# The queries of a cross-attention are made inside the stage of keys and values

## The chip, the cores and the metric

The kernel runs on one core of a Trainium2 chip. The time is the device time of one execution in microseconds (us). It is compared as the median of several executions. One profiled execution gives the trace, with a span a little shorter than its own time.

The engines are TensorE (PE; PEld are its weight loads), VectorE (DVE), ScalarE (ACT), GpSimd (POOL) and SyncE (SP), which here only issues DMAs. A DMA issued by SyncE or ScalarE is shown as SPq or ACTq.

## The reference, cut to what matters

Two blocks follow each other; the change touches the attention of the first. Its input is x (16 x 56 tokens, 256 columns) and a context of 16 x 1500 rows.

```python
h = layernorm(x)
q = (h @ Wq + bq) / sqrt(16)             # all 896 tokens against all 24000 keys, 16 heads of 16
k, v = split(ctx @ Wkv + bkv)
q = fq_sym(q, axis=-1)                   # s = max(|q|)/127 over a token's head; round(q/s)*s
k = fq_sym(k, axis=-1)                   # the same for each key's head
v = fq_sym(v, axis=2)                    # one scale for a column over all keys
p = fq_unsigned(softmax(q @ k.T))        # scale from the row's maximum
x = x + (p @ v) @ Wp + bp
```

A mixture of experts, a second attention that is a running sum, and a second mixture of experts follow.

## The kernel before, in words

The program is a row of stages with a barrier of all engines between them: queries (L233 to L340), keys_and_values (from L425), attention, and an epilogue with the experts. Within a stage each engine has its own program, written out by hand, and engines wait for one another by semaphores. There is no planner: the order on an engine is the order in the code.

**Stage of the queries.** 8 tiles of 112 tokens. VectorE makes the norm (LayerNorm.on_dve, ScalarE only the square root), TensorE transposes the normed tokens with 16 transposes (L217), VectorE copies them to hT, TensorE projects them with Wq (L229), VectorE adds the bias, scales by 1/4, and quantises: maximum of each group of 16 columns (L300), scale, reciprocal, product (L304), rounding (L305). It then splits a query into four bf16 parts: the integers, and high, middle and low part of the integers times their scale. TensorE turns the parts with 64 transposes (L280), VectorE copies them out of PSUM, and one DMA stores them as q_rows in DRAM (1024 rows of 896 tokens). The scales go to q_scale in DRAM. The stage uses 8 banks of PSUM and memory of its own.

**Stage of keys and values.** The context has 24000 rows. A tile is 125 rows, a step n is 4 tiles (500 rows), so there are NGEN = 48 steps; a half (n, p) is two tiles. On each engine:

- SyncE loads the context of a step into one of three buffers (load_ctx), stores the values of every second step, and from step 31 on loads the first keys of the attention.
- TensorE projects a tile with one bf16 matmul for the key bias (three rows, L569) and four fp32 matmuls of 256 columns (L571, key and value, two halves of the depth). Between the halves it turns the split keys of step n - 3 (L588, 8 transposes a tile into one of two banks, taken by turn_free) and computes the first head's scores of step n - 4 in seven pieces of 128 queries against 500 keys (L616, two banks, taken by s_free). These need q0, the integers of the first head's queries, three times one under another.
- VectorE takes, for each half m = 2n + p, the largest magnitude of each key's head (L772), the scale (L778), the reciprocal (L784) and the product (L788), rounds the half before it (L690, gives kr_ready), releases the bank (k_free) and reduces the values (L719, waits for v_biased) and the pieces (L704).
- GpSimd, in each step: add_bias on the values (L833, waits for v_kept), scaling of the rounded keys (L858, waits for kr_ready), low part of the step before (L845), the rest after the high part (L863), and scale_parts (L824 to L827).
- ScalarE copies the values out of PSUM (L889), makes the high and middle parts (L933, L937), copies turned keys (L905) and issues their store (L913). values_kept(n, 1) at the end of its step gives v_free, v_kept and cx_free. The scales of every twelve steps are turned too: turn_scales on TensorE (L605, three tiles) and copy_scales on ScalarE, at n = 14, 26 and 38.

Before its first matmul TensorE waits for q0 (three small loads from q_rows), for the bias (nine small operations of VectorE, L746 to L754, which split the key bias into three bf16 rows) and for the weights.

**Attention.** It reads q_rows, k_rows, v_raw and q_scale. Its key buffers k1 and k2, its e_home and others are allocated for both stages; the stage of keys and values keeps its context, weights and values in e_home.

## Time and profile before

| | |
|---|---|
| median of 3 executions | 5015.03 us (5010.8 to 5016.0) |
| profiled execution | 5015.38 us, span 5013.5 us |
| PE busy | 4772.9 us, 95% |
| DVE busy | 4098.5 us, 82% |
| ACT busy | 3914.2 us, 78% |
| POOL busy | 3674.2 us, 73% |
| granted TensorE clock, mean | 0.975 |

The page also shows the span in 40 slices of 125 us. A digit is the busy share in tenths, PEclk the granted clock in tenths of full speed (2.4 GHz):

```profile
PE   4999999999999999999999999999999999887979
DVE  5888888989989898989898998999898989673242
ACT  0555558999999999999999999999999999881110
POOL 1777777888888888888888888888888888761000
PEclk7999998999999999999999999999999999998989
```

The first slice holds the queries and the start of keys and values, the next five the rest of keys and values, the bulk the attention. Only the first slice has a low TensorE share and a low clock.

### The profile page before, as it was taken

How to read it: one execution, taken by the hardware profiler on the slowest of the kernel's cores; microseconds unless marked ns; L12 is line 12 of the kernel's file. 1: busy time of each engine (PE TensorE's matmuls, PEld its weight loads, DVE VectorE, ACT ScalarE, POOL GpSimd, SP SyncE). 2: the span in 40 equal slices, each digit the busy share in tenths (PEclk: the TensorE clock that was granted, in tenths of full speed). 3: DMA queues.
4: the chain of work that ended last, by engine and by line, in shares of the span. 5: the costliest groups of instructions: out<-in, count | busy, mean ns of one | idle time of the engine just before them, and what ended most of it. 6: DMA issues, size and time to landing. Idle time of an engine off the chain costs nothing. (4 is left out here: it accounts for less than half of the span.)

```text
span 5013.5 us, 167294 instructions
## 1 busy us (share of the span) xinstructions
PE 4772.9 (95%) x53759; PEld 2021.5 (40%) x53759; DVE 4098.5 (82%) x7048; ACT 3914.2 (78%) x6650; POOL 3674.2 (73%) x3914
## 2 busy tenths in 40 slices
PE   4999999999999999999999999999999999887979
PEld 3666653333333333333333333333333333224645
DVE  5888888989989898989898998999898989673242
ACT  0555558999999999999999999999999999881110
POOL 1777777888888888888888888888888888761000
PEclk7999998999999999999999999999999999998989
DMA  2555551111111111111111111111111111432000
GB/s 65 149 157 160 168 153 45 32 32 33 30 30 36 31 31 32 31 31 33 33 30 34 32 30 30 33 34 31 32 31 31 33 33 48 140 113 85 35 1 8
DMA packets 222962, 270.06 MB, mean 54 GB/s; under 512 B 34299, under 2 KB 202899, under 8 KB 221379
## 3 DMA queue, kind: packets, MB, share of 16 engines
q1 hardware_dynamic: 168771, 205.60, 14.9%
q10 hardware_dynamic: 53376, 53.76, 3.4%
q8 instruction: 490, 8.03, 0.7%
q14 instruction: 325, 2.66, 0.2%
HBM read 174.76 MB, written 82.97 MB: 51 GB/s over the span
## 5 line engine op out<-in xcount | busy, mean ns | idle before, releaser
L1484 ACT ACTIVATE e_home<-ps_sweep,sk 125x448 f32<-125x448 f32 x6144 | 3500.7, 633 | 220.2 <-ACTq L1483 116.7
L1515 DVE TENSOR_REDUCE unit_max<-ps_sweep 128x1 f32<-128x500 f32 x5040 | 3034.4, 671 | 262.9 <-DVEq L1514 247.9
L1709 POOL TENSOR_SCALAR r<-e_home 125x896 f32<-125x896 f32 x2976 | 2783.7, 950 | 587.3 <-POOLq L1708 524.2
L1220 PE MATMUL ps_sweep<-q,k 54*128 54x448 bf16 x5760 | 1864.6, 354 | 9.0 <-ACT e_home L1484 1.5
L1275 PE MATMUL ps_av<-e_home,zt 126*17 126x224 f32 x24576 | 1706.7, 353 | 1.0 <-issue 0.9
L1251 PE MATMUL ps_sweep<-k,q 48*128 48x500 bf16 x5040 | 1554.2, 378 | 14.7 <-PEq L1250 11.7
L1270 PE MATMUL ps_av<-r,vt 125*16 125x224 f16 x12288 | 852.2, 267 | 23.9 <-PEq L1261 14.2
L1251 PEld LDWEIGHTS ps_sweep<-k,q 48*128 48x128 bf16 x5040 | 316.9, 94 | 1054.4 <-issue 1049.2
L1220 PEld LDWEIGHTS ps_sweep<-q,k 54*128 54x128 bf16 x5760 | 530.3, 93 | 519.9 <-issue 409.5
L1275 PEld LDWEIGHTS ps_av<-e_home,zt 126*17 126x17 f32 x24576 | 626.8, 96 | 2.9 <-issue 2.3
L1270 PEld LDWEIGHTS ps_av<-r,vt 125*16 125x16 f16 x12288 | 299.7, 85 | 713.9 <-issue 713.4
L1868 ACT ACTIVATE gate<-ps_sweep 128x448 f32<-128x448 f32 (+1 forms) x74 | 40.2, 543 | 326.9 <-ACTq L1867 326.8
L704 DVE TENSOR_REDUCE unit_max<-ps_first 128x1 f32<-128x500 f32 x322 | 210.7, 670 | 77.3 <-DVEq L703 76.4
L1808 PE MATMUL ps_sweep<-hT,gu_w 128*128 128x448 f32 (+1 forms) x592 | 257.1, 558 | 3.4 <-PEq L1846 3.4
L571 PE MATMUL ps_k<-e_home 128*125 128x256 f32 x768 | 253.4, 412 | 0.0
L1879 DVE TENSOR_TENSOR weighted<-ps_sweep,gate 128x448 f32<-128x448 f32 (+1 forms) x74 | 46.2, 625 | 241.5 <-DVEq L1878 241.5
L571 PE MATMUL ps_v<-e_home 128*125 128x256 f32 x768 | 233.8, 387 | 0.0
L420 POOL TENSOR_SCALAR vt<-vr 125x192 f16<-125x192 f32 x256 | 229.2, 895 | 0.4 <-POOLq L102 0.4
L905 ACT ACTIVATE krows<-ps_krows 128x1000 bf16<-128x1000 bf16 x192 | 184.1, 1006 | 38.2 <-ACTq L904 38.2
L414 POOL TENSOR_TENSOR vr<-vr,v_inv 125x192 f32<-125x192 f32 x256 | 154.3, 603 | 9.7 <-POOLq L412 9.4
L571 PEld LDWEIGHTS ps_v<-e_home 128*125 128x125 f32 x768 | 147.7, 192 | 23.2
L1808 PEld LDWEIGHTS ps_sweep<-hT,gu_w 128*128 128x128 f32 (+1 forms) x592 | 112.5, 194 | 88.9 <-issue 84.5
(257 smaller groups left out, 2887.5 us busy)
## 6 DMA issues: line engine op xcount, KB each, us to landing
k_rows<-krows ACTq DMA_DIRECT2D x48, 1000.0 KB, 6.5
k<-k_rows SPq DMA_DIRECT2D x408, 93.8 KB
k<-k_rows SPq DMA_DIRECT2D x120, 281.2 KB
e_home<-in_ctxT SPq DMA_DIRECT2D x48, 500.0 KB, 4.1
vr<-v_raw SPq DMA_DIRECT2D x128, 187.5 KB
cb<-in_ctxT SPq DMA_DIRECT2D x16, 1500.0 KB, 6.4
v_raw<-e_home SPq DMA_DIRECT2D x12, 1000.0 KB
v_raw<-vb SPq DMA_DIRECT2D x12, 1000.0 KB
```

The costliest lines, as they stand in the source:

```text
L420: pool_done(pool.tensor_scalar(x[:, tiles, :], vr[:, tiles, :], ROUND, ROUND, ALU.add, ALU.subtract))
L571: last = [pe.matmul(ps[:, i, :], cx[u][:, c, tile], wkv[:, c, lo:lo + DIM], start=(c == 0 and lo > 0), stop=(c == NC - 1)) for ps, lo in h ...
L704: top = dve.tensor_reduce(unit_max[:, b, n:n + 1], first_bank(n, b)[:, 0:GK], axis=AX.X, op=ALU.max)
L905: copied = act.activation(rows[u][:, :, i * KT:(i + 1) * KT], pst[copied_turns.next()][:, :, 0:KT], ACT.Copy)
L1220: pe.matmul(score_bank(i, g, False)[:, 0:HALF], k2[u][:, i * KT:i * KT + P], q2[y][:, g * HALF:(g + 1) * HALF], start=True, stop=True, til ...
L1251: pe.matmul(ps[:, 0:SB], q1[y][rows, b * QB:(b + 1) * QB], k1[u][rows, at * SB:(at + 1) * SB], start=True, stop=True, tile_position=(ROWS1 ...
L1270: pe.matmul(psav[c:c + HDIM, lo:hi], vt[u][:, i + s, :], words[:, g, 2 * lo:2 * hi:2], start=False, stop=False, skip_group_check=True, til ...
L1275: last = pe.matmul(psav[c:c + WIDE, lo:hi], zt[u][0:ONES_ROW + 1, i + s, :], e[(i + s) % SLOTS][0:ONES_ROW + 1, g, lo:hi], start=False, st ...
L1484: act.activation(e[i % SLOTS][0:KT, g, :], score_bank(i, g, both)[0:KT, 0:HALF], ACT.Exp, scale=sk[u][:, i:i + 1]).then_inc(e_wrote, 1)
L1515: top = dve.tensor_reduce(unit_max[:, b, j * NPIECE + at:j * NPIECE + at + 1], ps[:, 0:SB], axis=AX.X, op=ALU.max)
L1709: pool.tensor_scalar(r[i % SLOTS][:, :, :], e[i % SLOTS][0:KT, :, :], 1.0, HALFWORD, ALU.mult, ALU.add)\
L1808: last = pe.matmul(ps[0:n, 0:HALF], ffn.gu_w[:, x, at:at + n], hT[:, c, g * HALF:(g + 1) * HALF], start=(c == 0), stop=(c == NC - 1))
```

## The change

The stage of the queries is removed. Its work stands in the stage of keys and values:

- **SyncE** loads the key bias and the query bias first, then the weights and context, Wq between them. It stores the query scales after step 5 and loads them back as sq after step 8. The three loads of q0 are gone.
- **VectorE** makes the bias rows for both biases at once (512 columns), then the whole norm, then begins step 0. Ahead of m = 4 it makes the query scales (query_scales), ahead of m = 5 the integers and a threefold copy of the first head's (query_ints), ahead of m = 7 it copies q0.
- **TensorE** transposes the normed tokens after the half (0, 1), projects the queries after the half (1, 0), with their bias as a matmul, turns the first head's integers after (3, 0), and turns two of the eight blocks of q_rows in each of the steps 8, 9, 10 and 12.
- **ScalarE** copies hT in step 0, copies the queries out of PSUM with the factor 1/4 in step 1, makes the high and middle parts ahead of steps 5 and 6, and in steps 8, 9, 10 and 12 copies two blocks each and issues their stores, ahead of values_kept(n, 1).
- **GpSimd** multiplies the integers by the scales ahead of step 2, subtracts ahead of steps 4 and 6, and sets the pads of the key buffers ahead of step 26 instead of before step 0.
- **Memory**: the queries lie where the scales' second parts and turned rows lie later (t_home), q_parts, Wq, the turned rows and scales where the attention's keys lie later (k_home, one tensor for k1 and k2), the PSUM of the projection in the four banks of turned keys and pieces, v_wide in hT.

The core of the diff:

```diff
+QTURNS = (8, 9, 10, 12)
-    def queries():
...
-    stage(queries)
...
+            sp.dma_start(bk[:, 0:DIM], bcast(t["L0_xattn_bkv"][0:DIM], PARTS)).then_inc(bk_landed, 16)
+            sp.dma_start(bk[:, DIM:], bcast(t["L0_xattn_bq"], PARTS)).then_inc(bk_landed, 16)
             sp.dma_start(wkv[:, :, :], halves_of(t["L0_xattn_Wkv"])).then_inc(wkv_landed, 16)
             load_ctx(0)
+            sp.dma_start(wq, halves_of(t["L0_xattn_Wq"])).then_inc(wq_landed, 16)
...
-                sp.dma_start(q0[i * HDIM:(i + 1) * HDIM, :], q_rows[0:HDIM, :]).then_inc(q0_landed, 16)
...
+            def project_queries():
+                pe.wait_ge(wq_landed, 16).then_inc(wq_landed, -16)
+                pe.wait_ge(hT_ready, 1).then_inc(hT_ready, -1)
+                for i in range(NTT):
+                    pe.matmul(psp[:, i, :], ones[:, 0:TT], bias[:, DIM:], start=True, stop=False)
+                    for c in range(NC):
+                        last = pe.matmul(psp[:, i, :], hT[:, c, i * TT:(i + 1) * TT], wq[:, c, :], start=False,
+                                         stop=(c == NC - 1))
+                last.then_inc(q_ready, 1)
+            def turn_queries(b):
+                if b == 0:
+                    pe.wait_ge(ql_ready, 1).then_inc(ql_ready, -1)
+                ps = pst[turned.next()].rearrange("p b k -> p (b k)")
+                pe.wait_ge(turn_free, 1).then_inc(turn_free, -1)
+                for i in range(NTT):
+                    last = pe.transpose(ps[:, i * TT:(i + 1) * TT], q_parts[:, i * NROWS + b * P:i * NROWS + (b + 1) * P],
+                                        ident_b[0:TT, 0:TT])
+                last.then_inc(rows_full, 1)
...
-            pe.wait_ge(q0_landed, 48).then_inc(q0_landed, -48)
...
             for n in range(NGEN):
                 piece = pieces(n - 4)
+                if n == 4:
+                    pe.wait_ge(q0_ready, 1).then_inc(q0_ready, -1)
                 for p in range(2):
                     project(n, p, piece)
                     turn(n - 3, 2 * p, piece)
+                    if (n, p) == (0, 1):
+                        pe.wait_ge(h_ready, 1).then_inc(h_ready, -1)
+                        transpose_tokens(h, ps_q).then_inc(h_turned, 1)
+                    if (n, p) == (1, 0):
+                        project_queries()
+                    if (n, p) == (3, 0):
+                        turn_first_queries()
+                if n in QTURNS:
+                    for b in range(2):
+                        turn_queries(QTURNS.index(n) * 2 + b)
...
+            def query_scales():
+                dve.wait_ge(q_kept, 1).then_inc(q_kept, -1)
+                dve.sem_inc(s_free, 2)
+                dve_done(dve.tensor_reduce(q_amax, q_groups(), axis=AX.X, op=ALU.max, apply_absolute_value=True))
+                dve_done(dve.tensor_scalar(q_sc, q_amax, 1.0 / QMAX, TINY, ALU.mult, ALU.max))
+                dve.sem_inc(sc_ready, 1)
+                dve_done(dve.reciprocal(q_amax, q_sc))
...
             dve_done(dve.memset(v_tops[:, 0, :], 0.0))
             dve.sem_inc(k_free, 2)
-            dve.sem_inc(s_free, 2)
+            dve.wait_ge(x_landed, 16).then_inc(x_landed, -16)
+            norm.on_dve().then_inc(h_ready, 1)
...
+                if m == 4:
+                    query_scales()
+                if m == 5:
+                    query_ints()
+                if m == 7:
+                    dve.wait_ge(q0_made, 1).then_inc(q0_made, -1)
+                    dve_done(dve.tensor_copy(q0[:, :], q0_turned))
+                    dve.sem_inc(s_free, 1)
+                    dve.sem_inc(q0_ready, 1)
                 maximum(n - 4, 4 * p)
...
+                if n == 2:
+                    pool.wait_ge(ints_ready, 1).then_inc(ints_ready, -1)
+                    pool.tensor_tensor(q_groups(), q_part(0), per_group(q_sc), ALU.mult).then_inc(qv_ready, 1)
+                if n == 4:
+                    pool.wait_ge(qh_ready, 1).then_inc(qh_ready, -1)
+                    pool.tensor_tensor(q_groups(), q_groups(), q_part(1), ALU.subtract).then_inc(qr_ready, 1)
+                if n == 6:
+                    pool.wait_ge(qm_ready, 1).then_inc(qm_ready, -1)
+                    pool.tensor_tensor(q_part(3), q_groups(), q_part(2), ALU.subtract).then_inc(ql_ready, 1)
...
                 add_bias(n)
...
+            def copy_queries(b):
+                u = b % 2
+                if b >= 2:
+                    act.wait_ge(q_stored[u], 16).then_inc(q_stored[u], -16)
+                act.wait_ge(rows_full, 1).then_inc(rows_full, -1)
+                act.activation(q_rows_sb[u], pst[copied_turns.next()].rearrange("p b k -> p (b k)")[:, 0:TOK], ACT.Copy)\
+                   .then_inc(q_copied, 1)
+                act.wait_ge(q_copied, 1).then_inc(q_copied, -1)
+                act.sem_inc(turn_free, 1)
+                act.dma_start(q_rows[b * P:(b + 1) * P, :], q_rows_sb[u]).then_inc(q_stored[u], 16)
```

## Rows read from the trace of the kernel before

**Rows 1.** Busy time by stretch: stretch, length, busy (instructions) by engine, clock, DMA share, GB/s.
```profile
40.00:60.00 20.00, 4.47 (x49) 4.50 (x50) 17.28 (x48) 0.00 (x0) 0.00 (x0) 0.50 0.00 0
200.00:300.00 100.00, 97.13 (x554) 63.84 (x553) 78.83 (x141) 52.85 (x60) 73.67 (x60) 0.98 0.54 160
```
**Rows 2.** Timeline, stage of the queries: start, us, engine, line, op, out<-in, count, idle before.
```profile
6.74 2.71 DVE L197 BATCH_NORM_STATS2 ln_statsq<-resid 112x6 f32<-112x256 f32 x8 [4.75 <-DVEq L170]
...
15.49 3.22 PE L217 MATMUL ps_q<-ident,h 112*128 112x112 f32 x16 [15.49 <-PEq L269]
...
33.88 2.29 DVE L300 TENSOR_REDUCE q_amax<-q 112x128 f32<-112x2048 f32 x1 [0.15 <-DVEq L98]
...
37.88 2.29 DVE L304 TENSOR_TENSOR q<-q,q_amax 112x2048 f32<-112x2048 f32 x1
```
**Rows 3.** Timeline, start of keys and values: bias chain, first matmul, two later tiles.
```profile
73.84 0.28 DVE L746 CAST kparts<-bk 3x256 bf16<-3x256 f32 x1 [11.88 <-DVEq L745]
...
77.23 0.47 DVE L754 SCALAR_TENSOR_TENSOR k_bias<-kparts,ident,k_bias 3x256 bf16<-3x256 bf16 x1
...
81.70 0.44 PE L569 MATMUL ps_k<-k_bias,k_ones 3*125 3x256 bf16 x1 [20.79 <-PEq L564]
...
88.61 0.32 PE L569 MATMUL ps_k<-k_bias,k_ones 3*125 3x256 bf16 x1
...
90.78 0.32 PE L569 MATMUL ps_k<-k_bias,k_ones 3*125 3x256 bf16 x1
```
**Rows 4.** Timeline, VectorE and GpSimd in steps 0 to 2.
```profile
97.08 0.69 DVE L772 TENSOR_REDUCE k_amax<-ps_k 125x32 f32<-125x512 f32 x1 [1.82 <-DVEq L771]
99.52 0.69 DVE L788 TENSOR_TENSOR k_scaled<-ps_k,k_inv 125x512 f32<-125x512 f32 x1
...
99.29 2.01 POOL L858 TENSOR_TENSOR e_home<-kparts,k_scale 125x1024 f32<-125x1024 bf16 x1 [2.82 <-POOLq L857]
...
111.87 2.01 POOL L858 TENSOR_TENSOR kq<-kparts,k_scale 125x1024 f32<-125x1024 bf16 x1 [1.88 <-POOLq L844]
...
120.83 2.35 POOL L833 TENSOR_TENSOR vb<-vb,bv 125x1024 f32<-125x1024 f32 x1 [0.27 <-POOLq L830]
124.93 2.01 POOL L858 TENSOR_TENSOR e_home<-kparts,k_scale 125x1024 f32<-125x1024 bf16 x1 [1.76 <-POOLq L844]
```
**Rows 5.** Timeline, step 4: TensorE's first maxima matmul and GpSimd's scaling op.
```profile
132.06 0.57 PE L616 MATMUL ps_first<-krows,q 48*128 48x500 bf16 x1 [3.54 <-PEq L615]
...
154.07 2.01 POOL L858 TENSOR_TENSOR e_home<-kparts,k_scale 125x1024 f32<-125x1024 bf16 x1 [2.63 <-POOLq L844]
```
**Rows 6.** Groups by line and shape, 150 to 700 us: count, busy, mean ns, idle before.
```profile
L845 POOL TENSOR_TENSOR kparts<-krest,kparts 125x1024 bf16<-125x1024 f32 x40 | 85.1, 2128 | 0.0
...
L588 PE MATMUL ps_krows<-ident_b,kparts 125*128 125x125 bf16 x1296 | 99.4, 219 | 0.0
```
**Rows 7.** Timeline, steps 14 and 15: scales turned, copied, and GpSimd behind them.
```profile
278.14 0.51 PE L605 MATMUL ps_krows<-ident_b,t_parts 125*128 125x125 bf16 x6 [0.43 <-PEq L602]
279.14 0.51 PE L605 MATMUL ps_krows<-ident_b,t_parts 125*128 125x125 bf16 x6 [0.49 <-PEq L602]
...
281.80 0.80 ACT L921 ACTIVATE t_rows_sb<-ps_krows 128x750 bf16<-128x750 bf16 x1 [0.27 <-ACTq L920]
...
283.10 2.35 POOL L833 TENSOR_TENSOR vb<-vb,bv 125x1024 f32<-125x1024 f32 x1 [2.02 <-POOLq L830]
290.96 2.01 POOL L858 TENSOR_TENSOR e_home<-kparts,k_scale 125x1024 f32<-125x1024 bf16 x1 [5.51 <-POOLq L844]
```
**Rows 8.** Busy time by stretch, for the granted clock (the number after POOL's).
```profile
15.00:17.00 2.00, 1.51 (x8) 1.54 (x9) 0.35 (x2) 0.00 (x0) 0.00 (x0) 1.00 0.00 0
...
82.00:84.00 2.00, 2.00 (x6) 1.55 (x6) 0.00 (x0) 0.00 (x0) 0.00 (x0) 0.50 0.00 0
...
282.00:284.00 2.00, 2.00 (x6) 1.62 (x5) 0.00 (x0) 1.45 (x2) 0.90 (x1) 0.50 0.72 236
```
**Rows 9.** Timeline, VectorE in step 2.
```profile
102.97 1.88 DVE L778 TENSOR_SCALAR k_scale<-k_amax 125x32 f32<-125x32 f32 x1
```

More of the change, by code:

```diff
@@ L568, in project @@
                         tile = slice((2 * p + i) * KT, (2 * p + i + 1) * KT)
-                        pe.matmul(psk[m % 2][:, i, :], ones[:, :], bias[:, :], start=True, stop=False)
+                        pe.matmul(psk[m % 2][:, i, :], ones[:, :], bias[:, 0:DIM], start=True, stop=False)
                         for c in range(NC):
@@ L849, in pool_program @@
             pool.memset(less[:, QUAD - 3:QUAD - 2], -1.0)
-            for u in range(2):
-                pool_done(pool.memset(k2[u][:, CK:], 0.0))
-                pool_done(pool.memset(k1[u][ROWS1:, CK:], 0.0))
             pool.wait_ge(bv_landed, 16).then_inc(bv_landed, -16)
@@ L961, in act_program @@
                     mid_part(n - 2)
+                if n == 1:
+                    keep_queries()
                 if in_stage(n):
```

229 lines of the change are left out of this document (106 added, 123 removed).

## The prediction

> **What bounds the kernel now.** I read the busy time in stretches first. From 40 to 60 us TensorE is busy 4.5 of 20 us and the granted clock is 0.50; this is the stage of the queries, in which the other engines are nearly idle beside VectorE. From 200 to 300 us, in the stage of keys and values, TensorE is busy 97.1 of 100 us [rows 1]. The timeline shows why the first stage is slow: it is one chain (load, norm, transpose, projection, quantisation, split into parts, transpose, store), each link on one engine [rows 2]. The next stage's first matmul starts at 81.70 [rows 3], so whatever the chain of queries costs stands ahead of everything. The stage of keys and values then runs in 48 steps. Its rhythm has two loops of nearly one length. GpSimd's: the scaling op of one step to that of the next takes 12.6 to 13.1 us, and GpSimd's idle time before it is 1.8 us or more each time (its own path through VectorE and back) [rows 4, 5]. TensorE's: two halves of two tiles of 2.17 us each [rows 3], four tiles of turned keys and seven matmuls for the first maxima, which makes 97% busy [rows 1]. So in this stage extra time on GpSimd and extra time on TensorE both count, but not twice where they fall into the same step. What comes after this stage is not touched, and I let it shift as a whole.
>
> **What the start gains.** The stage of the queries goes, and with it the barrier, the store of q_rows and the loads of q0 behind it. TensorE can begin when the bias is ready. x is loaded first and VectorE starts on it at 6.74 us [rows 2]; the two small loads of the key and query bias are issued right behind x, and I let them land with it, at 6.8. (Bounds: about 3 us earlier if they land on their own; 3 later if they share the queues with the weights behind them.) The bias chain of nine operations takes 77.70 - 73.84 = 3.9 us at 256 columns [rows 3]; at 512 I add 1.5 (bounds 0 and 3.9) and 0.2 for the memset behind it: first matmul at 12.4 us instead of 81.7. A rigid shift would be 69.3 us. x, the weights of keys and values and the first context tile are 1.9 MB; at the pace of x, 0.9 MB in the 6 us up to 6.74, they are there at 12 to 13 us, beside the bias, and I take no extra for them.
>
> **What the start gives back.** I follow the chain to the first step that has its counterpart in the trace, GpSimd's scaling op of step 2, at 124.93 before [rows 4]. VectorE, after the bias, does the whole norm: 6.74 to 15.49 is 8.75 us [rows 2], so 21.15. TensorE has made its two first halves by then (12.4 + 2 x 4.35 = 21.1, beside it). The 16 transposes take 3.2 us [rows 2]: 24.4. The third half (1,0) comes next, 4.35: 28.7, and hides ScalarE's copy of hT. The projection of the queries: 8 tiles, each one bias matmul and two fp32 ones, where a tile of keys and values has one bias and four and takes 2.17 [rows 3]; so between 1.09 and 1.6, I take 1.2, 8 x 1.2 = 9.6: 38.3. (The same work took 8.8 us before without a bias matmul, partly at half clock.) The half (1,1), 4.35: 42.7; ScalarE's four copies of the queries have 512 columns each, under 0.8 us by a copy of 750 [rows 7], and lie beside it. VectorE's step for that half, 97.08 to 100.21 [rows 4], is 3.1 with 0.2 of handover: 46.0. query_scales stands ahead of the next step and holds its k_free; the same three operations took 33.88 to 37.88 = 4.0 us [rows 2]: 50.0. From a key maximum to GpSimd's scaling op is 99.29 - 97.08 = 2.2 [rows 4]: 52.2. GpSimd's own step up to its next bias add is 120.83 - 111.87 = 8.95 [rows 4]: 61.2. Ahead of that add now stands the product of 2048 columns, twice the 1024 of the 2.01 us op [rows 4], 4.0: 65.2. From the add to the scaling op 124.93 - 120.83 = 4.1: 69.3. The shift left at this point is 124.93 - 69.3 = 55.6 us; 13.7 of the rigid 69.3 are given back. query_ints (3.7 us for its two large ops, 37.88 on in the old stage) lies behind the scales of step 2 and ends near 58, before GpSimd wants it at 61.2. The first queries' transposes and q0's copy lie in TensorE's and VectorE's wait for GpSimd. In step 4 TensorE already waited 3.54 us for the first kept rows [rows 5], and that wait hangs on the same GpSimd chain, so it only moves.
>
> **What the later insertions cost.** GpSimd has two more operations of 2048 columns, at steps 4 and 6, of the kind of its 1024-column subtractions of 2.13 us [rows 6]: 4.25 each. At step 4 GpSimd's idle before the scaling op was 2.63, 0.75 above the 1.88 of step 1 [rows 4, 5], so 3.5; at step 6 all of it, 4.25. Both ends: 0 if GpSimd's idle quarter took them, 4.25 each. What waits behind them: the bias add, VectorE's maximum of the values, k_free, and so TensorE. ScalarE's two casts of 2048 columns at steps 5 and 6 (at most 2.2 us each at the pace of 0.80 us for 750 columns [rows 7]) fall where TensorE waits on GpSimd. The moved memsets of the key pads (four of 0.1 us with waits, about 1 us) are at step 26, where GpSimd waits for ScalarE anyway.
>
> **The turns of the queries** at steps 8, 9, 10 and 12: each adds two tiles of eight transposes to TensorE and two copies with a DMA issue each to ScalarE, ahead of the release of v_free and v_kept. The nearest thing in the trace is the turn of the scales at step 14, three tiles in the same place: its first tile starts at 278.14 after a wait of 0.43, so the last tile of keys ended at 277.7; its second starts at 279.14 after a wait of 0.49 for a free bank and takes 0.51 [rows 7]. Two tiles thus end 2.0 us after the last tile of keys. ScalarE's third copy of scales ends at 282.6 and GpSimd's add starts at 283.10 after a wait of 2.02, where 0.27 is usual [rows 4, 7]. My two copies have 896 columns (0.95 each by the same pace) and an issue each, and end about 0.3 us before that: 1.4 late on GpSimd. The larger of the two delays counts: 2.05 x 4 = 8.2. Bounds: the bare transposes, 64 x 0.077 (99.4 us over 1296 of them [rows 6]) = 4.9, and step 14's full price on GpSimd, 2.02 - 0.27 before the add and 5.51 - 1.9 before the scaling op [rows 7], 5.3 each or 21.
>
> **The clock.** After the waits of step 14 the granted clock was 0.50 (1.2 GHz) [rows 8]: one tile of 2.17 us ran at half speed and took some 3.9, so 1.7 us, part of the 5.3. The insertions at steps 4 and 6 make TensorE wait up to 4 us each; the old wait of step 4 had this price already, so I take one 1.7 (ends 0 and 1.7 x 6 = 10). At the start of the program the clock was granted 1.00 (2.4 GHz) from 15 to 17 us, after 15 us without a matmul [rows 8], and I reckon the first halves at full speed. The Trainium skill, TensorE: Matmul & The Clock Gate (Part 1: The HAM clock gate), says that the throttled state is the default and activity releases it; by it the first half would take, as the one from 81.70 to 88.61 [rows 3], some 2.5 us longer, end past the norm, and the time would be 2.5 us longer. This trace's start is against it, the restart at 81.70 (0.50 from 82 to 84 [rows 8]) is for it; the sum goes without.
>
> One more rule is weighed and left out of the sum. A VectorE op that usually takes 0.20 us took 1.88 where it met GpSimd's op of 2.13 us, and ended with it [rows 9]. The Trainium skill, SBUF - State Buffer (Who interferes with whom), says that the port pair of the two is locked for a whole instruction. The new GpSimd operations are twice as long, so each can hold VectorE 4 us instead of 2; as VectorE's next wait is for GpSimd's add behind them, I expect that to lie in the 3.5 and 4.25 already counted.
>
> **Sum.** 55.6 - 3.5 - 4.25 - 8.2 - 1.7 = 38.0 us. The profiled execution took 5015.4 us (span 5013.5), the median is 5015.0: 4977.
>
> **Rivals.**
> A, the insertions hide. GpSimd is idle a quarter of the time and TensorE's waits in steps 3 to 8 take the turns; only the bare transposes count: 55.6 - 4.9 = 51 us, 4964. For it: the idle shares. Against: GpSimd's idle time is all in one place, behind its own add.
> B, a turn costs what step 14 costs, because the waits bring the half clock each time and ScalarE is late: 21 instead of 8.2, 4990. For it: step 14. Against: three tiles and six DMA issues there, two and two here.
> C, the start runs at half clock throughout, as TensorE waits between the early halves: transposes, queries and the two halves of the chain (3.2 + 4.35 + 9.6 + 4.35) double, 21.5 us more, 4999. Against: TensorE has hardly a gap between 12 and 43 us.
> D, slower. The queries shift the phase between TensorE and VectorE, so that each of the steps from 4 to 47 has one wait long enough to halve the clock as in step 14, 1.7 us each: 44 x 1.7 = 75 us, 5052. From 22 such steps on the gain is eaten. Against: from 200 to 300 us, with step 14 in it, TensorE is 97% busy and the clock 0.98 [rows 1].
> Chances: forecast 0.47 (its own range 4969 to 4985), A 0.20, B 0.24, C 0.05, D 0.04. A difference under 0.2% (10 us) can't be told from none: faster 0.93, same 0.03 (the upper tail of C and half-way cases of D), slower 0.04. Range 4960 to 4994, which takes in A, B and the bounds of bias and landing (3 us either way).
>
> **What would show it.** The first matmul of keys and values near 12.4 us; TensorE's query tiles ending near 38; GpSimd's scaling op of step 2 near 69; GpSimd's rhythm 13 us with about 3.5 to 4.5 more at steps 4 and 6 and about 2 more at 8, 9, 10 and 12; the stage's end 38 us earlier and all later stages as long as before. I am wrong if GpSimd's steps 4 and 6 are not longer (A), if steps 8 to 12 are 18 us each (B), if the clock between 20 and 45 us is 0.5 (C), or if the steady steps are longer than 13.3 (D).

## The result and the profile after

The changed kernel takes 5005.0 us (median of 20 executions, 4989.3 to 5017.2) against 5015.0 of the kernel before (20 executions beside it, 5010.0 to 5027.2). The ratio is 0.9981, 95% interval 0.9974 to 0.9988: faster, by 10 us, about the 0.2% that can just be told from no change. The forecast was 38 us, and 5005 lies above its range. The profiled execution took 4989.3 us, 26.1 less than the profiled one of before, and was the shortest of the 20; how far it stands for the others is the subject of three further executions below. Its span is 4988.0 us. Two lines of the slices, as for the kernel before:

```profile
PE   7999999999999999999999999999999999887979
...
PEclk9899989999999999999999999999999999998989
```

The first slice now has TensorE busy 7 tenths, where it had 4, and a clock of 9, where it had 7. But the second slice, 125 to 250 us, has a clock of 8, where it had 9. That slice holds the steps in which the queries are turned (8 to 12), and the insertion of step 6 before them.

The best single measure of a step is the start of GpSimd's scaling op, as in [rows 4, 5, 7]. Before, steps 2, 7, 13, 14 and 15 have it at 124.93 [rows 4], at the two starts below, and at 290.96 [rows 7] and 304.03:

```profile
193.15 2.01 POOL L858 TENSOR_TENSOR kq<-kparts,k_scale 125x1024 f32<-125x1024 bf16 x1 [1.95 <-POOLq L844]
...
272.60 2.01 POOL L858 TENSOR_TENSOR kq<-kparts,k_scale 125x1024 f32<-125x1024 bf16 x1 [1.89 <-POOLq L844]
```

After, steps 7, 13 and 14 (timeline of GpSimd; step 2 is shown further down at 74.91, and step 15 has 288.63):

```profile
152.10 2.01 POOL L874 TENSOR_TENSOR kq<-kparts,k_scale 125x1024 f32<-125x1024 bf16 x1 [2.93 <-POOLq L850]
...
254.39 2.01 POOL L874 TENSOR_TENSOR kq<-kparts,k_scale 125x1024 f32<-125x1024 bf16 x1 [1.97 <-POOLq L850]
275.57 2.01 POOL L874 TENSOR_TENSOR e_home<-kparts,k_scale 125x1024 f32<-125x1024 bf16 x1 [8.13 <-POOLq L850]
```

Subtracting step by step gives how much earlier the kernel after is, in its profiled execution:

| scaling op of step | before | after | earlier by | forecast |
|---|---|---|---|---|
| 2 | 124.93 | 74.91 | 50.0 | 55.6 |
| 7 (insertions behind) | 193.15 | 152.10 | 41.0 | 46.2 |
| 13 (turns behind) | 272.60 | 254.39 | 18.2 | 38.0 |
| 14 | 290.96 | 275.57 | 15.4 | 38.0 |
| 15 | 304.03 | 288.63 | 15.4 | 38.0 |
| 47, the last | 735.92 | 720.43 | 15.5 | 38.0 |

From step 15 on the two kernels keep step to 0.1 us. The turns took 22.8 us where 8.2 were forecast: the largest miss. Of the remaining 10 us of the profiled difference 9.5 lie in the attention, which is the same code. Its first and last exponential (all instructions of that line, minimum/median/maximum ns, first and last start), before and after:

```profile
L1484 ACT ACTIVATE e_home<-ps_sweep,sk x6144: 620/633/803, 776.7 to 4512.6; 125x448 f32<-125x448 f32 x199
```
```profile
L1539 ACT ACTIVATE e_home<-ps_sweep,sk x6144: 622/633/809, 760.9 to 4487.3; 125x448 f32<-125x448 f32 x199
```

That is 3735.9 and 3726.4 us. Four further profiled executions of the same kernel had 3729.6 to 3733.9, so a part of these 9.5 us is chance; one trace of before can't tell how much.

**The start, read closely.** TensorE's rows of after (a pair of 256-column matmuls usually takes 0.59 us), with the last operation of VectorE's norm among them; below them, the busy times from 15 to 17 us:

```profile
13.03 0.44 PE L507 MATMUL ps_k<-k_bias,k_ones 3*125 3x256 bf16 x1 [13.03 <-PEq L502]
13.40 1.22 PE L509 MATMUL ps_k<-e_home 128*125 128x256 f32 x2
...
16.83 0.32 PE L507 MATMUL ps_k<-k_bias,k_ones 3*125 3x256 bf16 x1
...
18.83 2.67 DVE L210 TENSOR_SCALAR t_home<-resid,ln_mvq,ln_stdq 112x256 f32<-112x256 f32 x8 [0.15 <-DVEq L99]
...
22.82 0.59 PE L509 MATMUL ps_v<-e_home 128*125 128x256 f32 x2
23.25 1.70 PE L221 MATMUL ps_q<-ident,t_home 112*128 112x112 f32 x16
```
```profile
15.00:17.00 2.00, 2.00 (x7) 1.30 (x5) 1.43 (x11) 0.17 (x1) 0.00 (x0) 1.00 0.00 0
```

The first matmul comes at 13.03 (forecast 12.4) and the transposes end at 24.9 (forecast 24.4). The projection of the queries starts at 29.21 and TensorE is through with it at 39.5 (forecast 28.7 and 38.3). Up to here the times are right to 1.2 us, but not by the steps of the forecast: the norm ends at 18.83 + 2.67 = 21.50, and the transposes start 1.75 us later, when TensorE is through with its half (0, 1). From 13.03 on TensorE has no gap; its first tile took 16.83 - 13.03 = 3.8 us instead of 2.17. Then VectorE and GpSimd:

```profile
45.19 2.24 DVE L784 TENSOR_SCALAR k_scale<-k_amax 125x32 f32<-125x32 f32 x1
...
56.12 3.32 DVE L734 TENSOR_TENSOR t_home<-t_home,k_home 112x2048 f32<-112x2048 f32 x1
59.58 2.92 DVE L735 TENSOR_SCALAR k_home<-t_home 112x2048 bf16<-112x2048 f32 x1
```
```profile
45.03 2.35 POOL L839 TENSOR_TENSOR e_home<-e_home,bv 125x1024 f32<-125x1024 f32 x1 [6.03 <-POOLq L836]
55.28 2.01 POOL L874 TENSOR_TENSOR kq<-kparts,k_scale 125x1024 f32<-125x1024 bf16 x1 [7.90 <-POOLq L850]
57.24 4.17 POOL L851 TENSOR_TENSOR kparts<-krest,kparts 125x1024 bf16<-125x1024 f32 x1
61.38 3.10 POOL L879 TENSOR_TENSOR krest<-kq,kparts 125x1024 f32<-125x1024 f32 x1
...
74.91 2.01 POOL L874 TENSOR_TENSOR e_home<-kparts,k_scale 125x1024 f32<-125x1024 bf16 x1 [1.76 <-POOLq L850]
```

The small VectorE op at 45.19 usually takes 0.20 us; beside GpSimd's add it takes 2.24, and the scaling op of step 1 comes at 55.28 instead of 52.2. GpSimd's two subtractions usually take 2.13 us [rows 6]; beside VectorE's query_ints they take 4.17 and 3.10. VectorE's two large ops there take 3.32 and 2.92, where the first's kind took 2.29 alone [rows 2].

**One turn step, read closely.** Timeline of TensorE, ScalarE and GpSimd of after in step 8:

```profile
157.72 0.55 PE L585 MATMUL ps_q<-ident_b,k_home 112*128 112x112 bf16 x8 [0.43 <-PEq L583]
159.58 0.70 PE L585 MATMUL ps_q<-ident_b,k_home 112*128 112x112 bf16 x8 [1.31 <-PEq L583]
...
156.56 1.91 ACT L921 ACTIVATE krows<-ps_q 128x1000 bf16<-128x1000 bf16 x2 [0.31 <-ACTq L920]
158.41 0.92 ACT L973 ACTIVATE k_home<-ps_q 128x896 bf16<-128x896 bf16 x1
...
162.22 2.35 POOL L839 TENSOR_TENSOR e_home<-e_home,bv 125x1024 f32<-125x1024 f32 x1 [1.64 <-POOLq L836]
169.64 2.01 POOL L874 TENSOR_TENSOR e_home<-kparts,k_scale 125x1024 f32<-125x1024 bf16 x1 [5.07 <-POOLq L850]
```

Busy times of after behind the turn of step 9 (engines in the order of the page, then the granted clock):

```profile
180.00:185.00 5.00, 5.00 (x12) 3.02 (x12) 0.68 (x1) 1.03 (x1) 2.26 (x1) 0.50 0.93 256
```

The second block waits 1.31 us, not the 0.49 of step 14 [rows 7], and it starts 0.25 us after ScalarE's copy of the *first* block ends (158.41 + 0.92). So it is released by that copy and not by the last copy of keys, which ended at 156.56 + 1.91 = 158.47, 0.86 us before it. The other three turn steps have the same pair of waits (0.43 and 1.31, 1.31, 1.30). Behind each the granted clock falls: in the stretches of 5 us that begin at 160, 180, 200 and 230 us it is 0.67, 0.50, 0.50 and 0.66. The bias add of GpSimd comes 1.4 us late (1.64 against 0.27 [rows 4]), as forecast, and the scaling op another 3.2 or more behind that.

The kernel before had the like of this wait in its step 14, one tile behind the two that [rows 7] show. The third tile of scales, and the copy of the first:

```profile
280.73 0.64 PE L605 MATMUL ps_krows<-ident_b,t_parts 125*128 125x125 bf16 x6 [1.09 <-PEq L602]
...
279.68 0.80 ACT L921 ACTIVATE t_rows_sb<-ps_krows 128x750 bf16<-128x750 bf16 x1 [0.80 <-PE ps_krows L605]
```

It waits 1.09 us and starts 0.25 us after that copy ends (279.68 + 0.80), and the half clock from 282 to 284 us [rows 8] stands behind this tile. So the second block of a turn is the like of the third tile of step 14, not of the second.

### The profile page after: what moved, and what is told of

The parts are those of the page before. It is cut to its first block and busy times, and to the rows that moved or that the text cites. A ratio compares the mean times of both kernels' runs of the same rounds, so it can differ in the third digit from the quotient of the medians.

```text
span 4988.0 us, 167320 instructions
## 1 busy us (share of the span) xinstructions
PE 4781.2 (96%) x53775; PEld 2028.2 (41%) x53775; DVE 4078.8 (82%) x6997; ACT 3929.0 (79%) x6666; POOL 3684.2 (74%) x3917
## 5 line engine op out<-in xcount | busy, mean ns | idle before, releaser
L1275 PE MATMUL ps_sweep<-q,k_home 54*128 54x448 bf16 x5760 | 1858.2, 354 | 8.1 <-ACT e_home L1539 1.1
L1306 PE MATMUL ps_sweep<-k_home,q 48*128 48x500 bf16 x5040 | 1555.0, 377 | 14.1 <-PEq L1305 7.6
L1306 PEld LDWEIGHTS ps_sweep<-k_home,q 48*128 48x128 bf16 x5040 | 317.1, 94 | 1055.5 <-issue 1049.9
L1275 PEld LDWEIGHTS ps_sweep<-q,k_home 54*128 54x128 bf16 x5760 | 530.4, 93 | 512.0 <-issue 401.6
L683 DVE TENSOR_REDUCE unit_max<-ps_q 128x1 f32<-128x500 f32 x322 | 211.0, 670 | 106.3 <-DVEq L682 105.5
L1934 DVE TENSOR_TENSOR weighted<-ps_sweep,gate 128x448 f32<-128x448 f32 (+1 forms) x74 | 46.2, 625 | 242.8 <-DVEq L1933 242.8
L921 ACT ACTIVATE krows<-ps_q 128x1000 bf16<-128x1000 bf16 x192 | 183.9, 1006 | 39.3 <-ACTq L920 39.1
L509 PEld LDWEIGHTS ps_k<-e_home 128*125 128x125 f32 x768 | 135.3, 196 | 37.4 <-issue 3.3
```

The source lines that it names most:

```text
L509: last = [pe.matmul(ps[:, i, :], cx[u][:, c, tile], wkv[:, c, lo:lo + DIM], start=(c == 0 and lo > 0), stop=(c == NC - 1)) for ps, lo in h ...
L683: top = dve.tensor_reduce(unit_max[:, b, n:n + 1], first_bank(n, b)[:, 0:GK], axis=AX.X, op=ALU.max)
L921: copied = act.activation(rows[u][:, :, i * KT:(i + 1) * KT], pst[copied_turns.next()][:, :, 0:KT], ACT.Copy)
L1275: pe.matmul(score_bank(i, g, False)[:, 0:HALF], k2[u][:, i * KT:i * KT + P], q2[y][:, g * HALF:(g + 1) * HALF], start=True, stop=True, til ...
L1306: pe.matmul(ps[:, 0:SB], q1[y][rows, b * QB:(b + 1) * QB], k1[u][rows, at * SB:(at + 1) * SB], start=True, stop=True, tile_position=(ROWS1 ...
```

## The experiments

The changed kernel is "after" below. "Last op" is GpSimd's scaling op of step 47 in the profiled execution, 735.9 before and 720.4 after. Beside the runs the kernel before had medians of 5014.9, 5015.8 and 5014.8.

| run | time, us (executions) | ratio to before, 95% | last op, us |
|---|---|---|---|
| after | 5005.0 (20) | 0.9981 (0.9974 to 0.9988) | 720.4 |
| after, again | 5001.6 (6) | 0.9971 (0.9959 to 0.9984) | 720.3 |
| early release | 4983.1 (5) | 0.9928 (0.9915 to 0.9940) | 707.1 |
| one block a step | 4978.5 (5) | 0.9931 (0.9918 to 0.9945) | 703.0 |
| before, keys in one tensor | 5015.1 (11) | 0.9998 (0.9989 to 1.0006) | 735.4 |
| early integers | 5005.0 (10) | 0.9977 (0.9966 to 0.9988) | 714.2 |
| insertions on VectorE | 4992.8 (5) | 0.9963 (0.9949 to 0.9976) | 710.6 |
| those and one block | 4990.7 (5) | 0.9946 (0.9933 to 0.9958) | 700.3 |
| one block and early release | 4987.7 (4) | 0.9941 (0.9928 to 0.9955) | 701.3 |
| early release, early integers | 4987.1 (5) | 0.9937 (0.9924 to 0.9951) | 716.5 |

**The changed kernel again** (no edit).

> The changed kernel once more, for a second profile. Of the 25.5 us that the first profile gained, 15.4 came out of the stage of keys and values and 9.5 out of the attention (3726.4 us from its first to its last exponential, 3735.9 before), while the medians are only 10 us apart. Theory 1: the attention's 9.5 us are chance and the waits of steps 8 to 12 bring the half clock by chance too: the attention is 3731 to 3740 us here, and GpSimd's steps 8, 9, 10 and 12 are a mixture of 17.5 and 20.5 us. Theory 2: the new place of the key buffers makes the attention shorter: 3726 us again.

Measured: 5001.6 us, the profiled execution 4992.2. Its steps have the same lengths as in the first trace to 0.1 us, turns included (17.5, 20.6, 20.5 and 17.5 us), and the attention took 3729.6, which is between what the two theories expected. So the step lengths read above are no accident of one trace, as far as two can say; later traces did differ (below).

**The bank released early.** In the code, copy_rows frees the bank behind each of the first three tiles of turned keys, but for the last one only store_rows does it, and store_rows stands at the start of ScalarE's next step. At step 14 it stands ahead of copy_scales. The edit puts it there in the turn steps too:

```diff
-                    if batch_of(n - 4) is None:
+                    if n - 1 in QTURNS:
+                        pass
+                    elif batch_of(n - 4) is None:
                         store_rows(n - 4)
...
                 if n in QTURNS:
+                    store_rows(n - 3)
                     for b in range(2):
```

> In steps 8, 9, 10 and 12 ScalarE releases the last key tile's bank and issues the store of the rows before it copies the two query blocks, not at the start of the next step. Theory 1: the second block's wait of 1.31 us is for that bank, and the sum of the waits halves TensorE's clock: the wait falls to about 0.5 us, the clock stays at 1.00, GpSimd's steps 8, 9, 10 and 12 take 15 to 15.5 us and not 17.5 to 20.6, and the kernel gains 10 to 14 us on the changed one. Rival: ScalarE's copies and issues, which hold v_kept, are the price: the release changes nothing, since one more issue stands ahead of the copies. Second rival: a run of transposes lets the clock fall whatever the waits: the wait shortens, the clock falls all the same, gain under 4 us.

Measured: 4983.1 us. TensorE in the first turn step and GpSimd's next two scaling ops (timeline); then the busy times from 155 to 225 us (after POOL's stands the granted clock), of this kernel and, in the last fence, of after:

```profile
164.87 0.55 PE L585 MATMUL ps_q<-ident_b,k_home 112*128 112x112 bf16 x8 [0.43 <-PEq L583]
165.87 0.55 PE L585 MATMUL ps_q<-ident_b,k_home 112*128 112x112 bf16 x8 [0.45 <-PEq L583]
...
174.34 2.01 POOL L874 TENSOR_TENSOR e_home<-kparts,k_scale 125x1024 f32<-125x1024 bf16 x1 [2.23 <-POOLq L850]
189.38 2.01 POOL L874 TENSOR_TENSOR kq<-kparts,k_scale 125x1024 f32<-125x1024 bf16 x1 [2.09 <-POOLq L850]
```
```profile
155.00:225.00 70.00, 66.51 (x427) 44.05 (x426) 54.56 (x96) 40.18 (x46) 48.38 (x38) 1.00 0.58 166
```
```profile
155.00:225.00 70.00, 64.79 (x343) 41.59 (x341) 43.12 (x77) 32.99 (x38) 39.49 (x32) 0.83 0.47 135
```

The second wait is 0.45, the clock stays at 1.00, and the turn step is 189.38 - 174.34 = 15.0 us: 2.0 above 13.0, the forecast's very price. Over steps 7 to 13 the turns cost 6.9 us in this kernel (159.24 to 245.63 is 86.4, against 79.45 before), where the forecast had 8.2 and after 22.8. The edit moves one thing, store_rows, which is the release of the bank and the issue of the rows' store behind it. So the failed step is shown: the bank comes free too late, the second wait is 0.86 us longer, and the half clock follows it. Over all traces the link is this: seven have the long second wait (five of after, early integers, insertions on VectorE), and in all 28 of their turn steps TensorE's matmuls slowed behind it; of the eight turn steps with 0.45 in its place (here and in the kernel with both repairs) one did.

The medians differ by 21.9 us, more than the 10 to 14 expected. In the traces the last op is 13.3 us earlier: 15.9 from the turns and 4.6 from step 14, less 6.8 that this execution lost more between steps 2 and 7.

**One block a step.** Eight steps turn one block each, so that no block waits for another's copy:

```diff
-QTURNS = (8, 9, 10, 12)
+QTURNS = (8, 9, 10, 12, 13, 15, 16, 17)
...
-                    for b in range(2):
-                        turn_queries(QTURNS.index(n) * 2 + b)
+                    turn_queries(QTURNS.index(n))
...
-                    for b in range(2):
-                        copy_queries(QTURNS.index(n) * 2 + b)
+                    copy_queries(QTURNS.index(n))
```

> One query block in each of the steps 8, 9, 10, 12, 13, 15, 16 and 17 instead of two in four of them. Nothing else moves. Theory 1: the first block's wait is only 0.43 us, so no wait of 1.31 us and no half clock: eight steps cost about 1.0 us each, 8 us in all where the four steps of the changed kernel cost 22.7; gain 10 to 15 us. Rival (ScalarE's copies and issues): the same eight copies cost the same, no gain. Second rival (transposes lower the clock): eight falls instead of four, slower.

Measured: 4978.5 us, the best of all kernels. TensorE in the first turn step (timeline), and the busy times of the same stretch:

```profile
158.12 0.55 PE L585 MATMUL ps_q<-ident_b,k_home 112*128 112x112 bf16 x8 [0.42 <-PEq L583]
```
```profile
155.00:225.00 70.00, 66.77 (x405) 43.89 (x403) 56.18 (x100) 38.77 (x44) 50.47 (x40) 1.00 0.57 161
```

Only the first wait is left (0.42, once 0.65), the clock is 1.00, and a turned step takes 14.4 to 14.6 us. Against the kernel before, the eight steps cost 9.5 us (6.0 up to step 13 and 3.5 from step 15 on; 8 were expected), where four steps with two blocks cost 22.8. It confirms the same cause by another edit. The median gained 26.5 us on after's, again more than the 10 to 15 expected. The two edits together gave 4987.7, no better than either.

**The layout alone.** The kernel before, with its key buffers laid in one tensor as in the changed kernel (the queries' stage kept):

```diff
+    k_home = sbuf(key_st, "k_home", [P, 4 * KHOME], bf16)
-    k1 = [sbuf(key_st, f"k1_{u}", [ROWS1 + MROWS, CK + P - KT], bf16) for u in range(2)]
+    k1 = [k_home[0:ROWS1 + MROWS, u * KHOME:u * KHOME + CK + P - KT] for u in range(2)]
```

> The kernel before with one change: its four key buffers lie in one tensor, as in the changed kernel. The queries keep their stage. If the place of the buffers makes the attention 9.5 us shorter, its time is about 5005 us and the attention 3726 us; if that was chance, the time is 5015 us and the attention 3731 to 3740.

Measured: 5015.1 us, ratio 0.9998 (0.9989 to 1.0006). The layout moves nothing, and the attention took 3733.6 us in its profile. So the place of the keys doesn't make the 9.5 us by which the attention was shorter in after's trace.

**The integers ahead of GpSimd's subtractions.** query_ints moved from m = 5 to right behind query_scales at m = 4, where GpSimd is idle:

```diff
                     query_scales()
-                if m == 5:
                     query_ints()
```

> The integers of the queries (three operations of VectorE, 3.7 us of work) are made right behind the scales, while GpSimd waits, and not half a step later beside GpSimd's low part and rest. In the changed kernel those two took 4.17 and 3.10 us where 2.13 is usual, and VectorE's two large ones 3.32 and 2.92 where 2.29 and 1.23 were measured in the old stage. Theory 1 (the two engines hold each other up, one whole instruction at a time): all four fall back to 2.13, 2.13, 2.29 and 1.23; but the next rounding comes 3.7 us later, so GpSimd's scaling op of step 2 stays within 1.5 us of 74.9. Rival (VectorE's operations are slow for their source or the clock): the durations stay at 3.3 and 2.9, and step 2 comes 3 us or more later.

Measured: 5005.0 us, no gain over after. The rows of VectorE and GpSimd:

```profile
52.98 2.29 DVE L734 TENSOR_TENSOR t_home<-t_home,k_home 112x2048 f32<-112x2048 f32 x1
55.42 1.23 DVE L735 TENSOR_SCALAR k_home<-t_home 112x2048 bf16<-112x2048 f32 x1
...
61.41 2.12 POOL L850 TENSOR_TENSOR kparts<-krest,kparts 125x1024 bf16<-125x1024 f32 x1
63.50 2.12 POOL L878 TENSOR_TENSOR krest<-kq,kparts 125x1024 f32<-125x1024 f32 x1
```

Apart from each other, all four operations have their usual lengths again: 2.29 and 1.23 on VectorE for 3.32 and 2.92, and 2.12 twice on GpSimd for 4.17 and 3.10. The mutual slowing is shown. But the scaling op of step 1 then waits for query_ints (59.44 for 55.28) and that of step 2 comes at 75.92 for 74.91. The 3 us saved on GpSimd are paid ahead of it, as Theory 1 expected: whether the ops meet isn't what bounds the start, that the work of query_ints is in the chain is.

**The insertions on VectorE.** The three operations of 2048 columns are taken from GpSimd and done by VectorE at m = 6, 8 and 12, ScalarE's two casts a step earlier:

```diff
+                if m == 6:
+                    dve.tensor_tensor(q_groups(), q_part(0), per_group(q_sc), ALU.mult).then_inc(qv_ready, 1)
+                if m == 8:
...
+                if m == 12:
...
-                if n == 2:
-                    pool.wait_ge(ints_ready, 1).then_inc(ints_ready, -1)
-                    pool.tensor_tensor(q_groups(), q_part(0), per_group(q_sc), ALU.mult).then_inc(qv_ready, 1)
```

> The product and the two subtractions of 2048 columns are VectorE's (ahead of m = 6, 8 and 12) and no longer GpSimd's; the casts of ScalarE follow one step earlier; the turns are as in the changed kernel, with their wait of 1.31 us. Theory 1 (GpSimd's chain sets the pace of steps 2 to 6, and TensorE's wait behind each insertion brings the half clock): step 2's scaling op comes 2 to 4 us earlier, steps 4 and 6 take 13.0 to 15.5 us and not 16.9, and the stage gains 5 to 10 us on the changed kernel. Rival: VectorE is as much on the path as GpSimd, and 2.3 us on it cost what 4.1 on GpSimd did: gain under 2 us.

Measured: 4992.8 us. The product, and GpSimd's next scaling op:

```profile
67.72 4.11 DVE L768 TENSOR_TENSOR t_home<-k_home 112x2048 f32<-112x2048 bf16 x1
...
73.95 2.01 POOL L872 TENSOR_TENSOR e_home<-kparts,k_scale 125x1024 f32<-125x1024 bf16 x1 [4.26 <-POOLq L857]
```

The product takes 4.11 us on VectorE (GpSimd's bias add starts at 67.34, beside it), and GpSimd waits 4.26 before its scaling op instead of 1.76: step 2 comes 1.0 us earlier, not the 3.7 that the product took on GpSimd. Steps 4 and 6 took 13.7 and 15.4 us instead of 16.9, but steps 3 and 5 took 15.7 and 16.5 instead of 13.6 and 15.5. By step 7 the kernel is 3.8 us ahead of after's first profile, by the last op 9.9; the 6.0 us between lie in the turn steps, two of which took 17.5 us instead of 20.5, as they also do in other executions of after. So of the 5 to 10 us that Theory 1 expected only 3.8 can be put down to the edit, and the insertion costs time on either engine, since a step goes through both. With one block a step it gave 4990.7 us:

> e_single and e_dve together: one query block in each of eight steps, and no work of the queries on GpSimd. If the two costs are separate, their gains add: 4978.5 less the gain of e_dve, 4968 to 4975. If both were one loss of clock, it is 4977 to 4980.

It has the earliest last op (700.3) but not the best time: 4990.7 us is above both expectations. The same holds for one block with the early release (701.3):

> One block in each of eight steps, and the bank of the last key tile released ahead of its copy. With one block the 0.43 us wait is for the bank of the tile before, which is released as before, so there is nothing left to gain: 4978 to 4982, GpSimd's turn steps 14.4 us as in e_single. If the late release cost something of its own (the rows' store or v_free late), it is 3 us or more faster than e_single.

Its time, 4987.7 us, is above the 4978 to 4982 expected, although its turned steps took 14.05 to 14.3 us, less than the 14.4 expected: 4 us less over the eight. Both kernels had a few us more in the attention of their traces (3740.4 and 3737.2 us). Under about 10 us, five executions don't rank kernels.

**Where the timed executions lose more than the profiled one.** Three more profiled executions of the changed kernel as it is.

> The changed kernel as it is, one more profiled execution. Open is why its timed executions have a median of 5005 us, 15 us above its profiled ones (4989.3 and 4992.2), with a lower mean clock (0.975 against 0.977). Theory P (the phase of the clock against the program is chance): some of the further profiled executions come out at 5000 us or more with a clock of 0.975 or less, and the trace then shows in which stage: if it is the attention, its length (first to last of its exponentials) is 3736 us or more instead of 3726.4 to 3729.6 and GpSimd's last scaling op of the stage of keys and values stays at 720.3. Theory Q (a profiled execution is a different case by itself): all three at 4989 to 4993 us with a clock of 0.977, and the gap can't be seen in a trace.

> The same kernel again, for the same question. Theory P: one in three or more at 5000 us or above, with the same stage longer as in the other slow one. Theory Q: 4989 to 4993 us.

> The same kernel again, for the same question. Theory P: one in three or more at 5000 us or above. Theory Q: 4989 to 4993 us.

Measured: 4996.8, 5010.2 and 4998.0 us, with mean clocks of 0.976, 0.973 and 0.975. The last ops are at 721.7, 734.9 and 719.4 and the attentions took 3730.7, 3730.8 and 3733.9 us. One of three is above 5000 us, so a profiled execution can be long too, and Theory Q fails as it stands. Theory P's guess that the stage of keys and values wouldn't move fails as well: of the 21.0 us between the span of the second (5009.0) and after's (4988.0), 14.5 lie in that stage, 4.4 in the attention and 2.1 behind it. Profiled executions may still be shorter on the whole: of the five of this kernel four took 4989.3 to 4998.0 us, and of its 24 others only two took less than 4998.0 (4996.9 and 4997.7). The second of the three, TensorE's two waits between 75 and 85 us (timeline), and a stretch behind them (busy times):

```profile
77.49 0.29 PE L507 MATMUL ps_k<-k_bias,k_ones 3*125 3x256 bf16 x1 [1.43 <-PEq L502]
82.33 0.57 PE L554 MATMUL ps_q<-krows,q 48*128 48x500 bf16 x1 [2.63 <-PEq L553]
```
```profile
85.00:90.00 5.00, 5.00 (x24) 2.81 (x23) 2.31 (x5) 1.61 (x2) 1.92 (x1) 0.50 0.35 111
```

The same in after's first trace:

```profile
77.20 0.29 PE L507 MATMUL ps_k<-k_bias,k_ones 3*125 3x256 bf16 x1 [1.43 <-PEq L502]
82.03 0.37 PE L554 MATMUL ps_q<-krows,q 48*128 48x500 bf16 x1 [2.62 <-PEq L553]
```
```profile
85.00:90.00 5.00, 4.70 (x31) 3.00 (x29) 4.37 (x8) 2.19 (x3) 3.11 (x2) 1.00 0.31 97
```

The waits are equal to 0.01 us. Behind them the matmul of 500 columns takes 0.57 us in one and 0.37 in the other, and the clock from 85 to 90 us is 0.50 in the one and 1.00 in the other, and the same from 90 to 95. Step 3's scaling op follows 15.3 us after step 2's against 13.6, step 4's 21.8 us later against 16.9. In all, from step 2 to step 7, the five executions of this kernel lose to the kernel before 9.0, 8.9, 15.8, 20.4 and 10.1 us; the turn steps behind them take 17.5 or 20.5 us each. A wait of 2.89 us near 106 us goes both ways too: in after the clock is 0.52 from 105 to 110 us, with one block a step it stays at 1.00 behind an equal wait. The time of this kernel thus depends on whether a wait of some 2.6 to 2.9 us takes the clock with it, and the kernel has more waits to offer: from 75 us (in the kernel before from the first matmul of this stage) to 240 us, TensorE's waits of over 1 us are 2.15 and 3.54 before, and 1.43, 2.62, 2.89, 3.44 and four of 1.3 after.

**Both repairs.** Early release with early integers.

> Both repairs at once: in the turn steps ScalarE stores the kept rows of the step before ahead of the copies of the queries, and VectorE makes the parts of the queries right behind their scales. If both costs are what the separate runs say, the turn steps stay at 15.0 us, steps 2 to 7 sum to what they did with the early parts (75.1 us in its trace from the step 2 scaling op at 75.9), and the last scaling op of the stage comes at 701 to 703 us against 707.1 with the early release alone; profiled near 4977 us, timed 4978 to 4983. Rival: the step after the insertion at step 4 takes the gain back as the phase of the clock shifts (the early release alone had 21.8 us at step 5 where the changed kernel had 16.9), and the last scaling op stays at 706 to 708, the time at 4983 or more.

Measured: 4987.1 us, last op at 716.5. The turns stay at 15.1 us but for one at 16.7, and the steps from 2 to 7 took 85.6 us, 9.5 more than in the kernel with the early integers alone (76.1, not the 75.1 of the expectation); the clock fell to 0.50 from 85 to 95 us, as in the early release alone. That is the rival's way, and with step 14 at 21.1 us the last op is later than even its 706 to 708. The early integers are worth nothing that can be measured. Busy times behind the turn at 16.7 us, that of step 10:

```profile
200.00:205.00 5.00, 5.00 (x15) 3.30 (x15) 1.90 (x4) 2.79 (x3) 2.39 (x3) 0.66 1.00 318
```

Its waits were 0.42 and 0.45 us, and the clock fell all the same. The early release makes the fall rare, it doesn't exclude it.

## Why the prediction was wrong

The side was right and the size wrong: 10 us instead of 38, and 26 in the profiled execution. The step that failed is the price of the turns: the forecast took the bank of the second block to be free after 0.49 us, it came free after 1.31, and with the half clock behind that wait the turns took 22.8 us instead of 8.2.

**First matmul, norm, transposes, projection, up to 39.5 us: right to 1.2 us, in part by luck** (forecast 12.4, 24.4, 38.3; measured 13.0, 24.9, 39.5). The forecast had the first halves at full speed and beside the norm. But the first tile took 3.8 us instead of 2.17, its pairs of matmuls 1.22 and 1.06 us instead of 0.59, and TensorE came to the transposes at 23.25, 1.75 us after the norm's end. At full speed it would have been there at about 13.03 + 2 x 4.35 = 21.7. What this cost, 1.6 us, the transposes gave back: they took 1.70 us, not the 3.2 of [rows 2]. The forecast had relied on the granted clock of 1.00 at 15 to 17 us [rows 8]. The same 1.00 stands over the same stretch of after, where matmuls ran at half pace, so that figure was no evidence of full speed, and the 3.2 us of the transposes that ran under it was no price at full speed. The Trainium skill, TensorE: Matmul & The Clock Gate (Part 1: The HAM clock gate), has the throttled state as the default. The slow first tile agrees with it.

**Start given back: 50.0 us left instead of 55.6.** Two terms failed. The step up to the scaling op of step 1 (52.2 forecast, 55.28 measured) took the queries' 1.2 us and 2.0 of the small op held at 45.19. The step from there to step 2's (17.1 forecast, 19.6 measured) has the subtractions at 4.17 and 3.10. The forecast put query_ints beside GpSimd at no cost because it ended in time. These rows show the two engines taking turns by whole operations: VectorE's first ends at 59.44, GpSimd's low part 1.97 us later at 61.41, VectorE's second 1.09 after that at 62.50, GpSimd's rest 1.98 later at 64.48, each nearly its usual length behind the other. The Trainium skill, SBUF - State Buffer (Who interferes with whom), has the port pair of the two locked for a whole instruction; the rows agree. It works both ways, as GpSimd's ops grow as well as VectorE's. That they went back to 2.12 each with the early integers shows it. But parted, they gave no time back: step 1 came 4.2 us later and step 2 1.0 later. So the term that failed here is the one that put query_ints at nothing, with or without the meeting.

**The insertions at steps 4 and 6: right sum in the profile, too low for other executions.** From step 2 to step 7 the profiled execution lost 50.0 - 41.0 = 9.0 us, against 3.5 + 4.25 + 1.7 = 9.45. By steps it was 3.1 and 3.9 at steps 4 and 6, another 2.5 and 1.3 at steps 5 and 7, and 1.7 less at step 3, where the wait of 2.62 us left the clock at 1.00 and the old one of 3.54 had not (0.66 from 130 to 140 us before). So the good sum owes something to luck. And the term for the clock, one loss of 1.7 with 0 and 10 as its ends, was a single value for something that varies: other executions lost up to 20.4 us here. The five traces lost 9.0, 8.9, 10.1, 15.8 and 20.4.

**The turns: 22.8 us instead of 8.2, the step that failed.** The forecast took both waits of step 14 (0.43 and 0.49 [rows 7]) for a turn, and gave the four turns no half clock. There store_rows stands ahead of the copies and frees the second bank; in the turn steps it comes a step later, so the second block waits 1.31 us for the copy of the first. This can be read in the code: who frees the bank that the second tile writes? With the wait at 0.45 the four turns cost 6.9 us, less than the 8.2 forecast, with the clock at 1.00 throughout, and the median was 4983.1, inside the forecast's range. So the mechanism of the cheap turn was right for a kernel that frees the bank early, and this kernel doesn't.

**Rival B** gave 4990 us with 21 us for the turns and the half clock each time; the profiled execution took 4989.3 with 22.8. It was the right account of the turns, except that ScalarE's lateness (1.4 us before the bias add) was only the smaller part. That the totals agree too is luck: the start gave 5.6 us less, step 14 took 2.8 more, and the attention gave 9.5 back. **Rival A** is out (steps 4 and 6 were longer), **C** too (the clock was 1.00 from 20 to 45 us), **D** too (the steady steps stayed at 13.0 to 13.7).

**Step 14** took 21.2 us where it took 18.4 before, 2.8 more; no term had it. The kernels with the early release and with one block a step had 16.6 in their traces, that with both repairs 21.1, and what decides there stays open.

**From the profile to the median.** In the changed kernel the profiled execution lay 15.7 us under the median. The long execution shows what can fill this: 14.5 us in steps 3 to 10, where the half clock stands, and some us in the attention. That it was these for each timed execution isn't shown, only that their mean clocks (0.972 to 0.977) on the whole fall as their times rise. The forecast's rule, that the profiled execution stands for the median, held for the kernel before (5015.4 and 5015.0), for the early release (4983.1 twice) and for one block a step (4978.5 twice). It missed in the three other kernels without the long turn waits: 4982.8 for 4987.7, 4982.4 for 4990.7 and 4991.8 for 4987.1. In five of the ten sets in the table, those of 20, 10, 6 and 4 executions and one of 5, the profiled one was the shortest, which chance alone would hardly give. So a part of the 15.7 us may belong to profiling itself, and how much stays open.

## What to carry to other kernels

Before pricing a piece of work by a like piece elsewhere in the trace, write down who releases each buffer that it uses and where that release stands in the other engine's program: one release a step late turned a 2 us insertion into 3.8 to 7.6 us. Price a wait on a nearly saturated TensorE by what it may do to the clock, as a spread and not as one value, and take several profiles before reading the median off one. Work moved beside another engine's large operations should be priced as work in the chain, and not at nothing because it ends in time. Before leaning on the granted clock of the first microseconds, check it against the length of the matmuls there.

## What the hardware showed unexpectedly

- Two equal chains of waits (1.43 and 2.62 us) left the clock at 1.00 in one execution and at 0.50 in another, worth 1.7 us in that step and 4.9 in the next.
- Waits of 0.43 and 1.31 us around a block of eight small transposes were followed by slow matmuls in all 28 turn steps of seven traces; 0.43 and 0.45 in one of eight; a single wait of 0.42 to 0.66 in none of 24.
- VectorE and GpSimd slow each other: 2048-column ops of 2.29 and 1.23 us took 3.32 and 2.92, 1024-column ops of 2.13 took 4.17 and 3.10, in the same 8 us.
- The matmuls between 13 and 16.8 us ran at half pace (pairs of 1.06 and 1.22 us), although the profile gives a granted clock of 1.00 from 15 to 17 us. It gives the same at the start of the kernel before [rows 8], where 16 transposes took 3.22 us against 1.70 here.
